# Attention: the division of the probabilities moved from ScalarE to VectorE

### What does this kernel compute?

```python
scores = jnp.einsum('blhd,bmhd->bhlm', q, k_full) * scale + mask
probs = jax.nn.softmax(scores, axis=-1)
out = jnp.einsum('bhlm,bmhd->blhd', probs, v_full)
out = out.reshape(B, L, NUM_HEADS * HEAD_DIM)
return out @ wo
```

### What does the change do?

VectorE multiplies the probabilities by the reciprocal right after making it, and does both ahead of the row maximum of the unit behind; ScalarE's division is gone. The low part of the values is subtracted one step earlier (step 2 instead of 3).

```diff
@@ block.scalar
-            def divide(g, b, n):
-                u, slot, keys = g * UNITS + n, n % 2, keys_of(n % 2)
-                act.wait_ge(s["rtotal_done"], u + 1)
-                act.activation(probs[:, slot, 0:keys], probs[:, slot, 0:keys], ACT.Copy,
-                               scale=rtotal[:, slot:slot + 1]).then_inc(s["probs_ready"], 1)
-
...
             exp(0, 0, 0)
-            divide(0, 0, 0)
...
-                ahead(divide, g, b, n + 1)
                 if lies(g):
                     pT_hi(g, n)
@@ block.vector
                 v.reciprocal(rtotal[:, slot:slot + 1], total[:, slot:slot + 1]).then_inc(s["rtotal_done"], 1)
+                v.wait_ge(s["rtotal_done"], u + 1)
+                keys = keys_of(n % 2)
+                v.tensor_scalar(probs[:, slot, 0:keys], probs[:, slot, 0:keys], rtotal[:, slot:slot + 1], None,
+                                ALU.mult).then_inc(s["probs_ready"], 1)
...
                 if n == 0 and lies(g - 1):
                     pT_lo(g - 1, UNITS - 1)
+                ahead(row_sum, g, b, n + 1)
                 ahead(row_max, g, b, n + 2)
-                ahead(row_sum, g, b, n + 1)
...
                     if lies(g + 1):
                         add_rope(g + 1, b + 1, 1)
+                        v_lo(g + 1, b + 1, 0)
+                        v_lo(g + 1, b + 1, 1)
                 if n == 6 and lies(g + 2):
                     add_rope(g + 2, b + 2, 0)
-                if n == 3 and lies(g + 1):
-                    v_lo(g + 1, b + 1, 0)
-                    v_lo(g + 1, b + 1, 1)
```

### What did one profiled run look like?

The page is one execution under the profiler, slowest core; times in us unless marked ns, Lnnn a source line. Parts: engine busy times, 40 slices in busy tenths (PEclk is TensorE's granted clock), DMA queues, the critical chain, the costliest instruction groups (busy, mean ns, idle before and its releaser), DMA issues. The chain is left out here.

```text
span 916.0 us, 16006 instructions
## 1 busy us (share of the span) xinstructions
PE 823.3 (90%) x5183; PEld 704.9 (77%) x5183; DVE 683.0 (75%) x1456; ACT 564.7 (62%) x1207; POOL 350.1 (38%) x404
## 2 busy tenths in 40 slices
PE   4898999999758899998999999999884899999995
PEld 3776788888646678877777777777672799999995
DVE  5775888888876777777777777777776488888882
ACT  2113332222237898888888888888872287777772
POOL 2100122223253554465455545554210334444322
PEclk9998999999788999999999999999997599999998
DMA  6001011110100010000100100000005578798831
GB/s 219 1 1 34 19 52 52 52 34 18 47 1 1 24 47 1 1 5 21 47 1 1 41 1 2 1 1 1 1 24 206 169 214 228 185 257 224 223 70 24
DMA packets 24249, 58.38 MB, mean 64 GB/s; under 512 B 5160, under 2 KB 11696, under 8 KB 23664
## 3 DMA queue, kind: packets, MB, share of 16 engines
q1 hardware_dynamic: 18128, 48.56, 16.4%
q0 software_dynamic: 5760, 7.87, 5.4%
q10 hardware_dynamic: 288, 1.05, 0.4%
HBM read 51.43 MB, written 6.03 MB: 63 GB/s over the span
## 5 line engine op out<-in xcount | busy, mean ns | idle before, releaser
L1320 DVE TENSOR_TENSOR PT_lo<-bank,PT_hi 128x384 fp32r<-128x384 f32 (+1 forms) x128 | 79.4, 620 | 60.1 <-ACT PT_hi L1048 60.1
L1041 ACT ACTIVATE probs<-probs,exp_rtotal 128x384 f32<-128x384 f32 (+1 forms) x128 | 85.9, 671 | 42.1 <-DVE exp_rtotal L1327 42.1
L1034 ACT ACTIVATE probs<-bank,exp_bias,r 128x384 f32<-128x384 f32 (+1 forms) x128 | 92.9, 725 | 4.3
L1313 DVE TENSOR_REDUCE negmax<-bank 128x1 f32<-128x384 f32 (+1 forms) x128 | 78.8, 616 | 14.0 <-PE bank L1148 12.3
L1593 POOL DMA_INDIRECT out_x<-d_y_rows,d_scatter_index x30 | 50.8, 1693 | 92.6 <-DVE d_y_rows L1808 88.1
L948 POOL TENSOR_TENSOR squares<-q_rows 128x512 f32<-128x512 f32 x32 | 33.8, 1058 | 119.5 <-ACT kv_rows L999 118.3
L1789 DVE TENSOR_TENSOR d_w_lo<-d_w_raw,d_w_hi 128x1024 fp32r<-128x1024 f32 x60 | 73.3, 1225 | 7.5 <-ACT d_w_hi L1622 6.9
L1157 PE MATMUL bank<-ident,probs 128*128 128x128 f32 x448 | 71.5, 277 | 6.8 <-ACT probs L1041 6.5
L957 POOL TENSOR_TENSOR r<-means,c_minus_half 128x6 f32<-128x6 f32 x32 | 46.0, 1437 | 76.4 <-DVE means L1277 76.4
L88 PE MATMUL bank<-d_hT_of_slot_hi,d_w_lo 128*128 128x256 f32 x240 | 69.7, 290 | 2.7 <-DVE d_hT_of_slot_lo L1799 2.7
L1048 ACT ACTIVATE PT_hi<-bank 128x384 fp32r<-128x384 f32 (+1 forms) x128 | 69.0, 539 | 1.5 <-PE bank L1157 1.4
(11 more groups left out here) (270 smaller groups left out, 2830.6 us busy)
## 6 DMA issues: line engine op xcount, KB each, us to landing
d_w_raw<-in_wd SPq DMA_DIRECT2D x60, 512.0 KB, 4.8
b_w_raw<-in_wb SPq DMA_DIRECT2D x17, 384.0 KB, 3.1
c_w_raw<-in_wqkv SPq DMA_DIRECT2D x4, 1024.0 KB, 4.9
c_wo_raw<-in_wo SPq DMA_DIRECT2D x4, 512.0 KB, 3.8
ctxT_raw<-in_ctxT ACTq DMA_DIRECT2D x2, 512.0 KB, 6.9
x<-in_x SPq DMA_DIRECT2D x2, 512.0 KB, 7.0
h_rows<-h SPq DMA_DIRECT2D x2, 512.0 KB, 6.2
out_x<-x SPq DMA_DIRECT2D x1, 1024.0 KB, 7.7
```

The costliest lines, as they stand in the source:

```text
L1034: act.activation(probs[:, slot, 0:keys], banks[slot][:, 0:keys], ACT.Exp, bias=bias[:, slot:slot + 1], scale=r[:, b % 4, n % 2, n // 2:n / ...
L1041: act.activation(probs[:, slot, 0:keys], probs[:, slot, 0:keys], ACT.Copy, scale=rtotal[:, slot:slot + 1]).then_inc(s["probs_ready"], 1)
L1313: v.tensor_reduce(negmax[:, slot:slot + 1], banks[slot][:, 0:keys], AX_X, ALU.max, negate=True).then_inc(s["negmax_done"], 1)
L1320: v.tensor_tensor(PT[1][at], banks[2 + j][:, 0:kt * P].rearrange("p (k n) -> p k n", k=kt), f32(PT[0][at]), ALU.subtract).then_inc(s["pT_l ...
```

### How fast was the old version?

| what | value |
|---|---|
| time, median of 3 runs | 916.46 us (916.33 to 918.86) |
| time of the profiled execution, and its span | 917.82 us, 916.0 us |
| TensorE matmuls busy | 823.3 us (90%) |
| VectorE busy | 683.0 us (75%) |
| ScalarE busy | 564.7 us (62%) |
| division on ScalarE, 128 times | 85.9 us, 671 ns each |
| exponential on ScalarE, 128 times | 92.9 us, 725 ns each |
| row maximum on VectorE, 128 times | 78.8 us, 616 ns each |

### Faster or slower?

Run time went up by 0.91%.

The changed kernel took 924.84 us, median of 6 runs (924.33 to 925.48), against 916.83 us (914.91 to 918.86) for the kernel before: ratio 1.0091, 95% interval 1.0073 to 1.0108. It is slower by 8 us. The profiled execution has a span of 922.5 us instead of 916.0, so the traces show 6.5 of the 8 us.

What follows compares the result with a forecast made beforehand. TensorE bounds attention (282.8 of 300 us busy), with VectorE rising level at 281; the stretch takes 306 to 308 us, so 8 to 11 us more over all 128 units, nothing outside: 925 us, range 904 to 940.

Steps and rivals of the forecast that it cites:

- the order: On VectorE, the row maximum of unit n+2 now stands behind the exponential, reciprocal and division of unit n+1.
- the serial loop: In attention, exponential (0.73), reciprocal (0.16), division (0.60) and row maximum (0.62) become one loop, about 2.6 us with bias and handoffs.
- VectorE's load: Between 355 and 655 us, divisions add 55 us to VectorE, which then stands at 281 of 300 us.
- the idle time that would remain: VectorE had 74 us idle; if a third remains, the 300 us stretch takes 306 to 308 us.
- the price of one division: On VectorE, about one element per ns behind a fixed cost: 0.54 us for 384, 0.67 for 512, 0.60 on average.
- the other side: ScalarE, relieved, delivers exponentials and copies early while VectorE just keeps up: about 905 us; chance of faster 0.28.
- the 9 us: TensorE's waits for the division between 355 and 655 us: 5.7 us in weight loads, 3.3 us in matmuls.

### Why the time rose by 8 us, and where the prediction was right and wrong

**The main cause.** The changed order puts the row maximum of unit n+2 behind the division of unit n+1 on VectorE, and ScalarE's next exponential needs that maximum. So the division lies in the loop from one exponential to the next. With only the order of these two turned back, the division staying on VectorE, the kernel took 906.42 us instead of 924.84: the order costs 18.4 us. With the order reciprocal, row maximum, division it took 902.75 us, though the row maximum still waits for the exponential and the same three instructions stand ahead of all that follows. ScalarE's bias, the first instruction of an exponential, waited 17.7 us for the row maximum in 300 us of the changed kernel, 1.2 and 1.6 us in those two.

**The 8 us are a balance of three large terms.** From 917 us, the division alone, with nothing else changed, gave 934.5 us: about 17 us more. Making the low part of the values one step earlier then took off some 28 us (906.4). The new order put 18.4 us on (924.8). With the low part back in step 3 under the new order the kernel took 952.9 us, so order and low part add up in either combination: about 18 us for the order and 28 us for the low part. (The four runs with the division alone lie between 929.8 and 939.2 us, so the sums are no closer than that.) The early low part in the kernel before, with the division on ScalarE, was not tried.

**How the price reaches TensorE: open.** Two things stand behind the division on VectorE: the row maximum, and in two steps of each group OT_lo, the low part of a finished output block, for which TensorE's value products wait. TensorE's wait for OT_lo grew from 3.8 us in 300 before to 23.1 in the changed kernel, and fell to 14.5 and 13.4 us in the two kernels with the division behind the row maximum. The fall of 9.7 us in the faster of them accounts for all that TensorE's idle time lost (26.8 to 17.5 us). In the step shown of the changed kernel OT_lo came last, and the exponential's path had 0.44 us to spare. On the other side, with OT_lo put ahead of the reciprocal that wait all but went (3.0 us), and the kernel lost 21 us more: VectorE then waited 21.9 us for the high part of that block inside the loop, and the bias waited 38.2 us for the row maximum. So a longer loop costs too, and a late OT_lo is where TensorE meets the cost in the changed kernel; no run parts the shares of the two.

**Right in the main: the order, and the serial loop.** The prediction named exponential, reciprocal, division and row maximum as one loop of about 2.6 us and expected the price there. Of these four only the division's place costs: with the division left on ScalarE and reciprocal and row maximum exchanged, the kernel took 913.84 us, no more than before. The trace shows 2.95 us from one exponential to the next in a step where the division was slowed to 1.02 us, against 1.95 us with the division taken out of the loop. The wait for OT_lo does not occur in the prediction.

**Right in its number, wrong as a reason: VectorE's load.** The prediction added 55 us of divisions to VectorE, called it level with TensorE, and took 8 to 11 us from the idle time that would remain. That sum gives the measured 8 us only by chance. With the row maximum ahead of the division VectorE was busy 281.3 of 300 us, as the prediction had it, and the kernel was faster than before by 1.3%. An engine at 94% cost nothing here as long as its work stood neither in front of the row maximum nor in front of the low part of the values.

**Missed: the low part of the values.** The prediction did not weigh the move from step 3 to step 2, though it is the largest term. In step 3 ScalarE's copy of the queries waits for that low part, the copy of the transposed probabilities stands behind it, and VectorE waits for that one in turn (2.39 and then 1.39 us in one step of the kernel with only the division moved). In that kernel the first of these waits came to 30.7 us in 300 us, and with the low part in step 2 to 13.2. It was there to be read: the kernel before already had ScalarE wait 15.0 us for the low part in 300 us.

**Mis-sized: the price of one division.** The prediction took one element per ns from two rows, and 0.60 us on average. Undisturbed, VectorE's multiplication takes 419 ns for 384 elements, about 485 for 512, and 286 for 128: 0.52 ns per element. The measured mean is 0.553 us, only because GpSimd slows part of them, up to 1.05 us. The mean of 409 ns for 256 elements that the price was taken from was that of another instruction, with two operations.

**Half right: the other side.** The prediction's other case was that ScalarE, relieved, delivers early while VectorE keeps up; TensorE would get back the 9 us that it waited for the division and as much again, then about 905 us. Moving the division and the low part, without the order, gives 906.4 us. But the 9 us did not come back: TensorE's waits for the division were 5.7 and 3.3 us in 300 before, in its weight loads and its matmuls, and 5.1 and 3.8 us in that kernel. What fell were its waits for exponentials (10.4 to 0.7 us in weight loads, 6.1 to 0.2 us in matmuls), while the wait for OT_lo rose from 3.8 to 14.5 us. TensorE's idle time even rose, from 17.2 to 19.6 us; it did more matmuls in less busy time (1811 in 280.4 us against 1776 in 282.8), for which no run gives the reason. So relieving ScalarE did pay, but the number came out by luck.

### What carries over to other kernels?

Before moving work to another engine, write down the loop that repeats in every unit and ask whether the moved instruction falls into it or beside it: here a division of 0.42 to 1.05 us per unit in front of the row maximum made the kernel 22 us slower than the same division behind it. A busy share near 100% is not yet a cost, and the longest wait on the bounding engine is not yet the cause; test by moving the same work, not by adding it up, and look which waits moved together. Small moves that ride along with a change are parts of it like any other, and one of them was the largest term here.

### What did the runs show of the hardware?

**Multiplying at 0.52 ns per element.** VectorE's multiplication of 32-bit data by a column grows by 0.52 ns per element (286, 419 and about 485 ns for 128, 384 and 512 elements). Its row maximum grows by twice that, 1.05 ns per element (550 and 684 ns for 384 and 512). The Trainium skill, "VectorE: DVE Perf Modes", section "The perf-mode tier table", lists this kind of instruction (`tensor_scalar`) from SBUF to SBUF at double rate for 32-bit data; the trace agrees.

**GpSimd holds it up.** All divisions of the changed kernel (duration ns min/median/max):

```profile
L1322 DVE TENSOR_SCALAR probs<-probs,exp_rtotal x128: 419/485/1045, 269.1 to 686.5; 128x384 f32<-128x384 f32 x64, 128x512 f32<-128x512 f32 x64
```

The slow ones stand where GpSimd makes its rope products: all 29 that took 0.6 us or more began while one was running. At 471.81 us a division began while a GpSimd product ran from 471.26 to 472.53, and took 1.02 us, to 472.83; GpSimd's next product, begun at 472.50, took 0.91 us where its neighbour of the same size took 0.72. However much of the product was left when a division of 512 elements began (0.36, 0.48 or 0.73 us), the division ended about 0.28 us behind it. The Trainium skill, "SBUF — State Buffer", section "Who interferes with whom", says that such a VectorE instruction and GpSimd share one pair of ports, and that the later one is blocked until the other is through. The trace agrees with that, for these products: 27 divisions that began during another GpSimd instruction, a power of six elements, were not slowed (0.49 us). The blocking alone is not what costs: in the fastest kernel, at 902.75 us, the divisions took 80.7 us in all against 70.8 in the changed kernel, up to 1.16 us each, but behind the row maximum. In front of it the blocking adds to the price, 0.53 of the 1.02 us in the step shown; how much of the 18 to 22 us it makes, no run shows.

**TensorE's clock fell behind its waits.** Busy times by engine of the changed kernel in stretches of 1 us (the granted clock third from the end):

```profile
416.00:417.00 1.00, 0.44 (x2) 0.40 (x3) 0.43 (x2) 1.00 (x4) 1.00 (x2) 1.00 0.00 0
417.00:418.00 1.00, 0.59 (x4) 0.18 (x2) 1.00 (x2) 0.37 (x1) 1.00 (x2) 1.00 0.00 0
418.00:419.00 1.00, 0.04 (x1) 0.07 (x1) 1.00 (x3) 0.71 (x2) 1.00 (x3) 1.00 0.00 0
419.00:420.00 1.00, 1.00 (x3) 0.81 (x4) 0.87 (x4) 1.00 (x4) 1.00 (x4) 0.55 0.00 0
420.00:421.00 1.00, 1.00 (x4) 0.81 (x3) 1.00 (x2) 0.10 (x1) 0.17 (x1) 0.50 0.00 0
421.00:422.00 1.00, 1.00 (x5) 0.70 (x5) 1.00 (x3) 0.00 (x0) 0.00 (x0) 0.50 0.00 0
422.00:423.00 1.00, 1.00 (x6) 0.91 (x5) 0.55 (x2) 0.37 (x1) 0.34 (x1) 0.74 0.00 0
```

TensorE was busy for 0.44, 0.59 and 0.04 of three microseconds, waiting for the exponential and then for OT_lo, and afterwards ran at half clock (1.2 GHz instead of 2.4), which cost 1.7 us of full-speed work (0.45 + 0.50 + 0.50 + 0.26). Between 290 and 680 us the changed kernel shows two such dips, 3.4 us together; the kernel before and the two with VectorE's division behind the row maximum, with the low part in step 2, show none there, and the two with the low part of the values in step 3 show six each, about 10 us. So a part of the prices above, up to 3.4 of the 18 to 22 us and 7 to 10 of the 28, is the clock that followed the waits and not the waits alone.
